# A recurrence and its projection as four diagonal 32x32 tiles, with attention stored in the order of the steps

## The chip, the core and the metric

The kernel runs on one core of a Trainium2 chip. TensorE multiplies matrices, VectorE (DVE in the profile) and ScalarE (ACT) work on elements, GpSimd (POOL) helps with small tiles, and SyncE (SP) issues transfers. The metric is the time of one execution on the device in microseconds (us); smaller is better.

## The reference

The input `x` has 16 images of 16x16 pixels and 32 channels. Three layers follow one another, each with a residual; the result has the shape of `x`. Cut to what matters:

```python
# layer 1: a 3x3 convolution gives an offset for each pixel; sample x there, bilinearly
x = x + conv_and_sample(group_norm(x), conv_W, conv_b)
t = x.reshape(16, 256, 32)                       # tokens
# layer 2: attention without weights
n = layer_norm(t)
t = t + softmax(n @ n.T / sqrt(32)) @ n
# layer 3: projection, batch norm over all tokens, then a recurrence over the 256 tokens
wx = layer_norm(t) @ W.T
wx = (wx - mean) * rsqrt(var + 1e-5) * gamma + beta
y = 0
for i in range(256):
    y = sigmoid(wx[:, i] + y @ V.T)
    ys[:, i] = y
out = t + ys
```

## The kernel before

**Layout.** The 128 partitions hold four images (`b` in a quad) by 32 channels; the 16 images make four quads (`q` = 0 to 3). The 32x32 matrices `W` and `V` stand four times on the diagonal of a 128x128 matrix that is zero elsewhere (`w_nat`, `v_nat`); `turn_weights` transposes both into `wv_t`. A product with `wv_t` thus treats all four images of a quad at once.

**The stages.** The group norm and the convolution (`convolve(q, dy)`) come first. Sixteen slots of the bilinear sampling follow. For each, TensorE spreads coordinates (`spread_coords`), ScalarE makes distances from them (`distances(slot, k)`, line 487) and VectorE turns half of them into weights (`negative_hats`, 1184); TensorE sums over columns (`inner_sums`, 746, 32x32 tiles), VectorE multiplies (`products(slot, i)`, 1192), and TensorE sums over rows (`outer_sums`, 763, tiles of 32 columns). `inner_sums` of a slot waits for both `products` of the slot before, as there is one pair of banks.

The attention goes quad by quad: `scores`, exponentials, `row_sums` (822), `attend` (835), then on VectorE `reciprocals` (1227), `scale_attention` (1232, it writes `attn`) and `add_residual` (1237, it writes `t2`). The second layer norm is `centre(1, q)` (784) on TensorE, `squares` (492) on ScalarE, `variance` (788) on TensorE, `root` (496 to 500) on ScalarE, and `normalise` (1209 to 1216) on VectorE, which writes `n2s`. `project(q)` (851) multiplies by W; two `statistics` (1241) read the projection.

**The recurrence.** A token's number is split into 64 chunks of 4 steps. All chunks run side by side, from a guessed state first, in four passes over the 4 steps (the first pass does two), each pass starting a chunk from the end of the chunk before it. So only 14 states follow one another instead of 256; a comparison at the end shows whether the passes agree. The work is split in two chains `c` of two quads. A step is: `lay_inputs` on VectorE (1376) writes the normalised input into PSUM; `recurrent` on TensorE (1027) adds V times the last state to it; `sigmoid_pass` on ScalarE (597) makes the new state. `lay_inputs` of a step waits for both chains' states of two steps before, since two PSUM banks alternate. In the last pass `out_states` (1036) transposes finished states into tokens, and `keep_result` (1387) adds `t2`'s tokens; it stands ahead of the next `lay_inputs` on VectorE.

`attn`, `t1` and PSUM hold tokens in natural order (chunk, then step); `t2`, `n2s` and the projection hold them by step, so that a step's columns lie together.

**What sets the order.** Every engine runs its own list of calls, written out by hand one after another, and waits on semaphores. An engine never goes past a call that waits. `keep_clock` (629) is a matmul of zeros that only keeps TensorE busy in the first 13 us.

## Time and profile before

| | us |
|---|---|
| median of three runs | 118.13 (118.08 to 118.18) |
| profiled execution | 118.23 |
| its span on the core | 115.8 |
| TensorE busy | 104.8 (90%) |
| VectorE busy | 90.1 (78%) |
| ScalarE busy | 74.1 (64%) |
| GpSimd busy | 18.3 (16%) |

The span is the profiler's time from the first to the last instruction; the execution's own time has 2.4 us more around it. The page gives sums and a strip of 40 slices. The table of windows gives busy time by stretch. The timeline lists instructions in order of time, merging neighbours of one line (x4 is four of them); PE rows are matmuls, PEld rows are their weight loads. An fp32 matmul appears as two loads and two matmuls, since fp32 is done in two passes. The chain of waits follows the work that ended last back to what released it. Busy shares are means over stages with different limits, so each stage has to be read by itself.

### The profile page before, as it was taken

How to read it: one execution, taken by the hardware profiler on the slowest of the kernel's cores; microseconds unless marked ns; L12 is line 12 of the kernel's file. 1: busy time of each engine (PE TensorE's matmuls, PEld its weight loads, DVE VectorE, ACT ScalarE, POOL GpSimd, SP SyncE). 2: the span in 40 equal slices, each digit the busy share in tenths (PEclk: the TensorE clock that was granted, in tenths of full speed). 3: DMA queues.
4: the chain of work that ended last, by engine and by line, in shares of the span. 5: the costliest groups of instructions: out<-in, count | busy, mean ns of one | idle time of the engine just before them, and what ended most of it. 6: DMA issues, size and time to landing. Idle time of an engine off the chain costs nothing.

```text
span 115.8 us, 3260 instructions
## 1 busy us (share of the span) xinstructions
PE 104.8 (90%) x1321; PEld 56.4 (49%) x1321; DVE 90.1 (78%) x190; ACT 74.1 (64%) x124; POOL 18.3 (16%) x47
## 2 busy tenths in 40 slices
PE   5999999999999999999999999999998779777950
PEld 2346764553343544434444354555664368555630
DVE  6339979638795895989799869499999997775663
ACT  4002650799689778899978796838854951666620
POOL 7885044479000000000000000000000001000000
PEclk9999999999999999999999999999999999999995
DMA  0456400000000000000000000000000000000044
GB/s 10 114 129 100 66 6 6 0 0 3 6 0 0 6 0 6 0 8 0 0 6 0 6 0 6 0 0 6 0 0 0 6 3 0 0 0 0 0 91 91
DMA packets 8181, 1.95 MB, mean 17 GB/s; under 512 B 7912, under 2 KB 7912, under 8 KB 8168
## 3 DMA queue, kind: packets, MB, share of 16 engines
q1 hardware_dynamic: 7640, 1.63, 6.9%
q8 instruction: 10, 0.16, 0.6%
q10 hardware_dynamic: 528, 0.13, 0.5%
q14 instruction: 3, 0.02, 0.1%
HBM read 1.23 MB, written 0.52 MB: 15 GB/s over the span
## 4 chain that ended last, share of the span: by engine, by line
issue 61%; PE 26%; ACT 6%; DVE 3%; POOL 3%; POOLq 1%; DVEq 0%
PE inner_bank L629 9%; PE pair_banks L1027 6%; PE sum_norm_banks L698 5%; POOL xb L427 3%; ACT ys L597 2%; ACT hats L487 2%; PE pair_banks L664 2%; PE inner_bank L1036 1%; ACT ends L597 1%; PE inner_bank L676 1%; PE inner_bank L654 1%; POOLq L62 1%; DVE pair_banks L1376 0%; PE pair_banks L708 0%; ACT xs L468 0%
## 5 line engine op out<-in xcount | busy, mean ns | idle before, releaser
L487 ACT ACTIVATE hats<-pair_banks,hat_mid 128x1024 f32<-128x1024 f32 x32 | 34.0, 1110 | 6.7 <-PE pair_banks L708 6.7
L1192 DVE SCALAR_TENSOR_TENSOR prod<-hats,inner_bank 128x512 f32<-128x512 f32 x32 | 20.7, 683 | 5.1 <-PE inner_bank L746 4.9
L746 PE MATMUL inner_bank<-hats,xb 32*32 32x256 f32 x512 | 17.5, 380 | 0.6 <-DVE prod L1192 0.5
L1184 DVE TENSOR_SCALAR hats<-hats 128x1024 f32<-128x1024 f32 x16 | 10.9, 689 | 3.2 <-ACT hats L487 3.2
L629 PE MATMUL inner_bank<-warm 128*128 128x512 f16 x35 | 11.1, 480 | 1.3 <-DVE warm L1070 1.3
L698 PE MATMUL sum_norm_banks<-xc,conv_wt 128*128 128x512 f32 x24 | 12.2, 618 | 0.0
L746 PEld LDWEIGHTS inner_bank<-hats,xb 32*32 32x32 f32 x512 | 7.8, 104 | 8.9 <-DVE prod L1192 4.8
L435 POOL TENSOR_TENSOR brstd<-bve,neg_half 128x1 f32<-128x1 f32 x1 | 0.6, 556 | 68.0 <-DVE bve L1363 68.0
L763 PE MATMUL sum_norm_banks<-prod,sum 128*32 128x256 f32 x128 | 9.8, 390 | 0.2 <-DVE prod L1192 0.2
L708 PE MATMUL pair_banks<-high,spread 32*128 32x256 f16 (+1 forms) x96 | 9.7, 310 | 0.0
L1376 DVE TENSOR_SCALAR pair_banks<-sum_norm_banks,gmv,bscale 128x256 f32<-128x256 f32 x13 | 7.1, 551 | 3.1 <-ACT ys L597 1.6
L1027 PE MATMUL pair_banks<-ys,wv_t 128*128 128x128 f32 x40 | 7.4, 307 | 1.9 <-ACT ys L597 1.4
L708 PE MATMUL pair_banks<-low,spread 32*128 32x256 f16 (+1 forms) x96 | 8.9, 303 | 0.0
L708 PEld LDWEIGHTS pair_banks<-high,spread 32*128 32x128 f16 x96 | 4.0, 91 | 8.1 <-issue 6.4
L597 ACT ACTIVATE ys<-pair_banks,gb 128x128 f32<-128x128 f32 x18 | 5.7, 366 | 2.9 <-PE pair_banks L1027 2.9
L1027 PEld LDWEIGHTS pair_banks<-ys,wv_t 128*128 128x128 f32 x40 | 5.5, 188 | 3.8 <-ACT ys L597 3.3
L451 ACT ACTIVATE sq<-xn 128x512 f32<-128x512 f32 x2 | 1.3, 630 | 9.4 <-DVE xn L1110 9.4
L629 PEld LDWEIGHTS inner_bank<-warm 128*128 128x128 f16 x35 | 4.0, 123 | 6.7 <-issue 3.9
L1227 DVE RECIPROCAL rden<-inner_bank 128x256 f32<-128x256 f32 x4 | 7.0, 1754 | 0.2
L427 POOL TENSOR_TENSOR xb<-xs,mask 128x128 f32<-128x128 f32 x16 | 6.5, 438 | 4.2 <-ACT xs L468 4.2
L698 PEld LDWEIGHTS sum_norm_banks<-xc,conv_wt 128*128 128x128 f32 x24 | 3.8, 189 | 3.7 <-issue 3.7
L763 PEld LDWEIGHTS sum_norm_banks<-prod,sum 128*32 128x32 f32 x128 | 2.6, 108 | 5.6 <-issue 3.6
(175 smaller groups left out, 174.8 us busy)
## 6 DMA issues: line engine op xcount, KB each, us to landing
xr<-in_x_dram SPq DMA_DIRECT2D x2, 256.0 KB
xt<-in_x_dram SPq DMA_DIRECT2D x8, 64.0 KB, 2.5
out_dram<-result SPq DMA_DIRECT2D x3, 128.0 KB, 2.1
wc<-in_L_conv_W_dram SPq DMA_DIRECT2D x2, 72.0 KB, 5.3
out_dram<-result ACTq DMA_DIRECT2D x1, 128.0 KB, 2.6
cb<-in_L_conv_b_dram SPq DMA_DIRECT2D x4, 0.1 KB, 2.8
w_nat<-in_L_ffn_W_dram SPq DMA_DIRECT2D x4, 4.0 KB, 1.7
v_nat<-in_L_ffn_V_dram SPq DMA_DIRECT2D x4, 4.0 KB, 1.6
```

The costliest lines, as they stand in the source:

```text
L427: pool.tensor_tensor(xb[:, slot, :, :, :], src, msk, ALU.mult).then_inc(xb_done, 1)
L487: act.activation(hats[:, slot % HBUF, k, :, :, :].rearrange("p h b m -> p (h b m)"), pair[1 - k][:, :], ACT.Abs, bias=hat_mid[:, 0:1]).the ...
L597: act.activation(states(k, s)[:, chain(c), :], pre(i if turn else 1, c).rearrange("p (q c) -> p q c", c=NCH), ACT.Sigmoid, bias=gb[:, 1:2] ...
L629: pe.matmul(G[1][:, :], warm[:, 0:P], warm[:, :], start=True, stop=True)
L698: ins = pe.matmul((RB if q == 0 else MA)[:, :], conv_wt[:, dy, :], xc[:, q * QB:(q + 1) * QB, dy:dy + HH, :].rearrange("p b r m -> p b (r ...
L708: return pe.matmul(pair[1 - k][:, half * 512 + i * n:half * 512 + (i + 1) * n], spread[rows, o, first:first + 8, :].rearrange("p c r -> p ...
L746: ins = pe.matmul(G[i][outs, :].rearrange("p (h b m) -> p h b m", h=2, b=2)[:, :, half, :], xb[rows, slot, j, :, :].rearrange("p c r -> p ...
L763: ins = pe.matmul(RB[j * C:(j + 1) * C, 0:T].rearrange("p (h m) -> p h m", h=2), sum16[:, j // 2, o, :], prod[:, slot % 2, j // 2, :, j % ...
L1027: return pe.matmul(dst, wv_t[:, 1, :], src, start=False, stop=True, skip_group_check=True)
L1184: dve.tensor_scalar(h, h, 1.0, 0.0, ALU.subtract, ALU.min).then_inc(hat_done, 1)
L1192: dve.scalar_tensor_tensor(out=prod[:, slot % 2, i].rearrange("p h b m -> p h (b m)"), in0=hats[:, slot % HBUF, 0, :, 2 * i:2 * i + 2, :]. ...
L1376: dve.tensor_scalar(dst.rearrange("p g (q c) -> p g q c", c=NCH), step_inputs(s).rearrange("p (g q) c -> p g q c", g=CHAINS), gmv[:, 0:1], ...
```

## The change

**Products.** `project` and `recurrent` issue four matmuls where they issued one. Each takes a 32x32 block of the diagonal of `wv_t`, the 32 partitions of one image, and writes 32 partitions of PSUM. What is multiplied by the zeros around the diagonal is left out. The semaphore is raised by the last of the four.

**Attention.** `scale_attention` writes `attn` in the order of the steps, so it writes with a stride where it wrote in a row; `add_residual` then reads `attn` in a row and only `t1` with a stride.

**Orders.** The lists of calls of TensorE, ScalarE and VectorE are written in another order in the stages up to the second layer norm; no call is added or dropped.

```diff
             def project(q):
                 pe.wait_ge(ln_done[1], q + 1)
-                pe.matmul(projected(q).rearrange("p (s c) -> p s c", s=CHUNK), wv_t[:, 0, :], n2s[:, :, q, :],
-                          start=True, stop=True).then_inc(wx_ready, 1)
+                for j in range(QB):
+                    r = slice(j * C, (j + 1) * C)
+                    ins = pe.matmul(projected(q)[r, :].rearrange("p (s c) -> p s c", s=CHUNK), wv_t[r, 0, r], n2s[r, :, q, :],
+                                    start=True, stop=True, skip_group_check=True)
+                ins.then_inc(wx_ready, 1)
...
-                return pe.matmul(dst, wv_t[:, 1, :], src, start=False, stop=True, skip_group_check=True)
+                for j in range(QB):
+                    r = slice(j * C, (j + 1) * C)
+                    ins = pe.matmul(dst[r], wv_t[r, 1, r], src[r], start=False, stop=True, skip_group_check=True)
+                return ins
...
-                dve.tensor_tensor(attn[:, q, :], G[0][:, 0:T], rden[:, q, :], ALU.mult).then_inc(attn_scaled, 1)
+                dve.tensor_tensor(attn[:, q, :].rearrange("p (s c) -> p c s", s=CHUNK), G[0][:, 0:T].rearrange("p (c s) -> p c s", s=CHUNK),
+                                  rden[:, q, :].rearrange("p (c s) -> p c s", s=CHUNK), ALU.mult).then_inc(attn_scaled, 1)
...
-                by_step = (t[:, q, :].rearrange("p (c s) -> p s c", s=CHUNK) for t in (attn, t1))
-                dve.tensor_tensor(t2[:, :, q, :], *by_step, ALU.add).then_inc(t_done[1], 1)
+                dve.tensor_tensor(t2[:, :, q, :], attn[:, q, :].rearrange("p (s c) -> p s c", s=CHUNK),
+                                  t1[:, q, :].rearrange("p (c s) -> p s c", s=CHUNK), ALU.add).then_inc(t_done[1], 1)
...
             row_sums(3)
+            centre(1, 1)
+            centre(1, 2)
             attend(3)
```

Three places show what the new lists do. In these rows `hats`, `ex` and `xb` are the exponentials, `n_tok` the tokens, `t` is `t1` or `t2`, and the brackets give the semaphores that an instruction waits for.

TensorE at the end of the attention, as a difference (line 822 is `row_sums`, 835 `attend`, 784 `centre`, 788 `variance`):

```order
 L835 MATMUL inner_bank<-hats,n_tok 32x256 x7
 L822 MATMUL inner_bank<-hats,ones 32x256 [waits rden_done,exp_done]
 L822 MATMUL inner_bank<-hats,ones 32x256 x7
+L784 MATMUL sum_norm_banks<-t,centre 128x256 [waits n1t_done,t2_done]
+L784 MATMUL pair_banks<-t,centre 128x256 [waits exp_done,t2_done]
 L835 MATMUL inner_bank<-hats,n_tok 32x256 [waits attn_scaled,n1t_done,exp_done]
 L835 MATMUL inner_bank<-hats,n_tok 32x256 x7
 L788 MATMUL sum_norm_banks<-ln_root,block 128x256 [waits ln2_squared]
```

The centrings of the second and third quad have moved ahead of the last `attend`; before, the first of them stood ahead of the last `row_sums`, the other behind the `variance`.

ScalarE at the same place, as a difference (512 is an exponential, 504 `copy_tokens`, 492 `squares`, 496 to 500 a `root`):

```order
 L492 ACTIVATE ln_root<-sum_norm_banks 128x256 [waits ln2_centred]
+L512 ACTIVATE hats<-pair_banks 128x1024 [waits score_ready] x2
 L504 ACTIVATE n_tok<-sum_norm_banks 128x256 [waits n1t_ready]
-L512 ACTIVATE hats<-pair_banks 128x1024 [waits score_ready] x2
+L492 ACTIVATE ln_root<-sum_norm_banks 128x256 [waits ln2_centred]
+L492 ACTIVATE ln_root<-pair_banks 128x256 [waits ln2_centred]
 L496 ACTIVATE ln_root<-sum_norm_banks,eps_ln 128x256 [waits ln2_var]
 L498 ACTIVATE ln_root<-ln_root 128x256 [waits ln2_log]
 L500 ACTIVATE ln_fix<-ln_root 128x256 [waits ln2_root]
-L492 ACTIVATE ln_root<-sum_norm_banks 128x256 [waits ln2_centred]
-L492 ACTIVATE ln_root<-pair_banks 128x256 [waits ln2_centred]
```

The squares of the second and third quad have moved ahead of the root of the first.

VectorE in the first slots of the sampling, before (1192 is `products`, 1179 `low_halves`, 1184 `negative_hats`, 1170 and 1175 `coordinates` and their clipping):

```order
L1192 SCALAR_TENSOR_TENSOR prod<-hats,inner_bank 128x512 [waits dist_done0,inner_ready]
L1179 TENSOR_TENSOR low<-coord,high 128x512 [waits high_done]
L1192 SCALAR_TENSOR_TENSOR prod<-hats,inner_bank 128x512 [waits inner_ready]
L1184 TENSOR_SCALAR hats<-hats 128x1024 [waits dist_done1] x2
L1170 TENSOR_TENSOR coord<-sum_norm_banks,grid 128x512 [waits conv_ready]
L1175 TENSOR_SCALAR coord<-coord 128x512 [waits coord_added]
```

The same place now, with line numbers six higher:

```order
L1185 TENSOR_TENSOR low<-coord,high 128x512 [waits high_done]
L1190 TENSOR_SCALAR hats<-hats 128x1024 [waits dist_done1]
L1198 SCALAR_TENSOR_TENSOR prod<-hats,inner_bank 128x512 [waits dist_done0,inner_ready]
L1198 SCALAR_TENSOR_TENSOR prod<-hats,inner_bank 128x512 [waits inner_ready]
L1176 TENSOR_TENSOR coord<-sum_norm_banks,grid 128x512 [waits conv_ready]
```

The halving that stood between the two products of a slot now stands ahead of both. At the start of the kernel, VectorE's `grid_points`, `double_spread` and `turn_sums` have moved behind the last `normalise_columns`, and TensorE's `columns(1)` behind `variances(1)`; in the sampling TensorE's `inner_sums(1)` has moved behind `spread_coords(3, 1)` and `spread_coords(2, 0)`, and ScalarE's `distances(2, 1)` behind `distances(1, 0)`.

## Rows read from the trace of the kernel before

**Rows 1.** The page: TensorE's granted clock in 40 slices of the span, in tenths.

```profile
PEclk9999999999999999999999999999999999999995
```

**Rows 2.** Table of windows: stretch, its length, busy us of each engine, clock.

```profile
10.00:70.00 60.00, 58.89 (x930) 29.03 (x936) 49.12 (x92) 45.70 (x63) 9.65 (x20) 1.00 0.05 8
```

**Rows 3.** Timeline of the sampling: start, length, engine, line, operation, idle before.

```profile
26.44 1.11 ACT L487 ACTIVATE hats<-pair_banks,hat_mid 128x1024 f32<-128x1024 f32 x1 [0.21 <-PE pair_banks L708]
...
28.53 1.10 PE L746 MATMUL inner_bank<-hats,xb 32*32 32x256 f32 x32 [0.20 <-DVE prod L1192]
...
30.27 0.69 DVE L1179 TENSOR_TENSOR low<-coord,high 128x512 f16<-128x512 f32 x1
...
37.29 0.69 DVE L1184 TENSOR_SCALAR hats<-hats 128x1024 f32<-128x1024 f32 x1
```

**Rows 4.** Timeline of the end of the attention, all engines.

```profile
85.39 1.07 PE L822 MATMUL inner_bank<-hats,ones 128*32 128x256 f32 x16
...
87.26 0.70 PE L788 MATMUL sum_norm_banks<-ln_root,block 128*128 128x256 f32 x2
...
87.79 0.59 PE L784 MATMUL pair_banks<-t,centre 128*128 128x256 f32 x2
88.31 0.42 DVE L1232 TENSOR_TENSOR attn<-inner_bank,rden 128x256 f32<-128x256 f32 x1
88.42 0.38 ACT L492 ACTIVATE ln_root<-pair_banks 128x256 f32<-128x256 f32 x1 [1.82 <-PE pair_banks L784]
...
89.31 0.43 DVE L1209 SCALAR_TENSOR_TENSOR n2s<-sum_norm_banks,ln_root 128x256 f32<-128x256 f32 x1
```

**Rows 5.** Groups of instructions: the residual; busy us, mean ns, idle before.

```profile
L1237 DVE TENSOR_TENSOR t<-attn,t 128x256 f32<-128x256 f32 x4 | 2.6, 656 | 0.1
```

**Rows 6.** Timeline of TensorE: one `outer_sums`, four tiles; the last projection.

```profile
44.37 0.64 PE L763 MATMUL sum_norm_banks<-prod,sum 128*32 128x256 f32 x8
...
94.07 0.70 PE L851 MATMUL sum_norm_banks<-n2s,wv_t 128*128 128x256 f32 x2 [0.54 <-DVE n2s L1216]
```

**Rows 7.** Instructions of a line: count, shortest, median and longest in ns.

```profile
L822 PE MATMUL inner_bank<-xb,ones x16: 379/379/379, 74.1 to 74.8; 128*32 128x256 f32 x16
...
L1027 PE MATMUL pair_banks<-ys,wv_t x40: 275/275/377, 98.7 to 110.6; 128*128 128x128 f32 x40
```

**Rows 8.** Chain of waits: start, length, work; one step of the recurrence.

```profile
102.45 0.50 PE pair_banks L1027 x2
...
102.97 0.38 ACT ends L597
```

**Rows 9.** Timeline of the recurrence's last steps, all engines.

```profile
107.18 0.56 PEld L1027 LDWEIGHTS pair_banks<-ends,wv_t 128*128 128x128 f32 x4 [0.39 <-ACT ends L597]
...
107.70 0.63 ACT L597 ACTIVATE ys<-pair_banks,gb 128x128 f32<-128x128 f32 x2 [0.32 <-PE pair_banks L1027]
...
108.12 0.75 PE L1027 MATMUL pair_banks<-ys,wv_t 128*128 128x128 f32 x4 [0.20 <-ACT ys L597]
108.37 0.55 DVE L1376 TENSOR_SCALAR pair_banks<-sum_norm_banks,gmv,bscale 128x256 f32<-128x256 f32 x1 [0.39 <-ACT ys L597]
108.60 0.25 PEld L1036 LDWEIGHTS inner_bank<-ident,ys 128*128 128x128 f32 x2
...
109.07 0.56 PEld L1027 LDWEIGHTS pair_banks<-ys,wv_t 128*128 128x128 f32 x4 [0.21 <-ACT ys L597]
...
109.13 0.42 DVE L1387 TENSOR_TENSOR result<-inner_bank,t_tok 128x256 f32<-128x256 f32 x1 [0.21 <-PE inner_bank L1036]
109.47 0.54 DVE L1376 TENSOR_SCALAR pair_banks<-sum_norm_banks,gmv,bscale 128x256 f32<-128x256 f32 x1
...
110.13 0.52 PEld L1027 LDWEIGHTS pair_banks<-ys,wv_t 128*128 128x128 f32 x4 [0.33 <-ACT ys L597]
```

**Rows 10.** Timeline of TensorE in the sampling: 32x32 tiles, then a convolution.

```profile
35.55 1.09 PE L746 MATMUL inner_bank<-hats,xb 32*32 32x256 f32 x32
36.58 0.70 PE L698 MATMUL sum_norm_banks<-xc,conv_wt 128*128 128x512 f32 x1
```

More of the change, by code:

```diff
@@ L528, in _ @@
             copy_images(1)
+            distances(1, 0)
             distances(2, 1)
             high_halves(1)
-            distances(1, 0)
             distances(3, 1)
@@ L540, in _ @@
             distances(5, 0)
+            high_halves(2)
+            distances(6, 0)
             distances(7, 1)
-            distances(6, 0)
             distances(8, 1)
@@ L548, in _ @@
             root(0, 0)
+            distances(10, 1)
             distances(9, 0)
-            distances(10, 1)
-            copy_tokens(0)
             high_halves(3)
@@ L554, in _ @@
             distances(10, 0)
+            copy_tokens(0)
+            distances(12, 1)
             squares(0, 1)
-            distances(12, 1)
             distances(11, 0)
@@ L563, in _ @@
             distances(14, 1)
+            squares(0, 2)
             distances(14, 0)
-            squares(0, 2)
             distances(15, 1)
@@ L863, in _ @@
             keep_clock(1)
-            columns(0)
-            means(1)
             keep_clock(1)
@@ L869, in _ @@
             keep_clock(1)
+            means(1)
+            columns(0)
             variances(0)
@@ L875, in _ @@
             keep_clock(1)
-            columns(1)
+            keep_clock(1)
             token_columns(0)
@@ L879, in _ @@
             variances(1)
+            columns(1)
             convolve(0, 0)
@@ L896, in _ @@
             convolve(2, 1)
-            inner_sums(1)
             spread_coords(3, 1)
             spread_coords(2, 0)
+            inner_sums(1)
             convolve(2, 2)
-            outer_sums(0)
-            outer_sums(1)
             spread_coords(4, 1)
@@ L917, in _ @@
             spread_coords(6, 0)
+            outer_sums(2)
+            outer_sums(3)
             convolve(3, 2)
@@ L929, in _ @@
             inner_sums(7)
+            spread_coords(10, 1)
             spread_coords(9, 0)
-            spread_coords(10, 1)
             outer_sums(6)
+            inner_sums(8)
             outer_sums(7)
-            inner_sums(8)
-            tokens(0)
             spread_coords(11, 1)
             spread_coords(10, 0)
-            centre(0, 1)
+            tokens(0)
             inner_sums(9)
@@ L942, in _ @@
             spread_coords(11, 0)
+            centre(0, 1)
             inner_sums(10)
@@ L945, in _ @@
             outer_sums(9)
+            spread_coords(13, 1)
             spread_coords(12, 0)
@@ L948, in _ @@
             outer_sums(10)
-            spread_coords(13, 1)
             spread_coords(13, 0)
             tokens(1)
+            inner_sums(12)
             outer_sums(11)
-            inner_sums(12)
             spread_coords(14, 1)
@@ L957, in _ @@
             inner_sums(13)
-            outer_sums(12)
+            variance(0, 2)
             spread_coords(15, 1)
             spread_coords(15, 0)
+            outer_sums(12)
             inner_sums(14)
-            variance(0, 2)
             scores(0, 0)
@@ L977, in _ @@
             scores(2, 1)
+            attend(1)
             row_sums(1)
-            attend(1)
-            tokens(3)
             centre(1, 0)
@@ L984, in _ @@
             row_sums(2)
+            variance(1, 0)
+            tokens(3)
             attend(2)
-            variance(1, 0)
+            row_sums(3)
             centre(1, 1)
-            row_sums(3)
+            centre(1, 2)
             attend(3)
             variance(1, 1)
-            centre(1, 2)
             variance(1, 2)
@@ L1247, in _ @@
             group_centre(1)
-            grid_points()
             group_square_sums(1)
@@ L1251, in _ @@
             normalise_columns(0)
-            double_spread()
+            normalise_columns(1)
             group_root(1)
-            centring()
-            normalise_columns(1)
             normalise_columns(2)
             normalise_columns(3)
+            turn_sums()
+            double_spread()
+            grid_points()
             coordinates(0)
@@ L1261, in _ @@
             coordinates(1)
+            negative_hats(0)
             clip_coordinates(1)
-            negative_hats(0)
             negative_hats(1)
-            turn_sums()
             products(0, 0)
             products(0, 1)
+            low_halves(1)
+            negative_hats(2)
             products(1, 0)
-            low_halves(1)
             products(1, 1)
-            negative_hats(2)
+            coordinates(2)
             negative_hats(3)
-            coordinates(2)
-            clip_coordinates(2)
             products(2, 0)
             products(2, 1)
+            negative_hats(4)
+            negative_hats(5)
+            clip_coordinates(2)
+            centring()
             products(3, 0)
-            negative_hats(4)
             products(3, 1)
-            negative_hats(5)
-            add_samples(0)
+            negative_hats(6)
             low_halves(2)
@@ L1305, in _ @@
             negative_hats(11)
+            split_tokens(0)
+            negative_hats(12)
             products(10, 0)
             products(10, 1)
-            negative_hats(12)
             normalise(0, 1, n1[:, 1, :])
```

41 lines of the change are left out of this document (19 added, 22 removed).

## The prediction

> **What bounds the kernel now.** Three views in turn. The page and the table of windows first: from 10 to 70 us TensorE is busy for 58.89 of 60 us at full clock [rows 1, 2], so in the convolution and sampling stages TensorE itself is the limit and 1.11 us of idle time is all that a better order can return there. The timeline next: from 85 to 94 us TensorE waits, and VectorE works without a break from the last reciprocal (ahead of the 88.31 row) through `scale_attention`, `add_residual` and four normalisations [rows 4]. Last the chain of waits: from 98.7 us on it is one strict alternation of a recurrent product (0.50) and a sigmoid (0.38) [rows 8], with a short handover after each; two steps last from 107.18 to 109.07 [rows 9], so one takes 0.945 us. There are 13 such steps and nothing in them overlaps the next one of its own chain. This last stage is where the change puts its new tiles.
>
> **The sum's base.** The profiled execution took 118.23 us (span 115.8, so 2.4 outside it). The median of the three runs is 118.13, 0.10 less; I add the terms to 118.23 and take 0.10 off at the end.
>
> **Part 1: the recurrent product.** One 128x128 fp32 product is two weight loads and two passes; now it is four 32x32 tiles, thus eight and eight. First the price of one product. Before: start to end 0.50, 0.49 without the handover. After: the nearest row has four tiles of 32 columns started together (`outer_sums`, 128x32, moving 256 columns), which take 0.64 from the first start to the last end [rows 6]. They move 256 columns, ours 128. The later pass of a product takes 379 ns with 256 columns and 275 with 128 [rows 7], so 0.104 less for each of two passes: 0.64 - 0.21 = 0.43. The saving is 0.06 a product: the array is not faster, but the first passes no longer wait for a load of 128 columns. The ends are 0 (the tiles' extra instructions cost what the loads save) and 0.08.
>
> If only this chain counted, a step would be 0.885. It doesn't, because VectorE lays the inputs two steps ahead. Follow it [rows 9]: the product that starts at 107.18 leads to the second chain's sigmoid, which ends at 108.33 (107.70 + 0.63). `lay_inputs` starts at 108.37 and ends at 108.92. Where the product waits for it alone, at 110.13 after a laying that ends at 110.01, the handover is 0.12, so the product of two steps later could start at 109.04. It started at 109.07. **The spare time of that second path is only 0.03 us over two steps.** Two steps along it take 1.15 + 0.04 + 0.55 + 0.12 = 1.86; the faster product shortens it once, by 0.06, to 1.80, so a step is 0.90, not 0.885. The product of 108.12 is the eleventh, so ten intervals lie before it: 10 x 0.945 = 9.45 becomes 0.885 + 9 x 0.90 = 8.985, a gain of 0.46.
>
> In the last pass the product alternates with `out_states`, transposes on the full 128x128 array. Now the tile form changes twice a step. Where the form changes in this trace, as from 32x32 to 128x128 at 36.58, the next starts 0.06 before the earlier ones end (35.55 + 1.09 = 36.64) [rows 10]; with one form the transposes' loads begin at 108.60, 0.27 before the products' end at 108.87 (108.12 + 0.75) [rows 9]. After, the second chain's product starts 0.27 behind the first and ends at 0.27 + 0.43 = 0.70, so the transposes start 0.64 after the step's start instead of 0.48: 0.16 later. Who waits for that: the transposes release `keep_result` (109.13), which stands ahead of `lay_inputs` (109.47) on VectorE, which releases the last product (110.13). So 0.16 is paid once, ahead of the last step; that step's own product is 0.06 faster. Recurrence: -0.46 + 0.16 - 0.06 = **-0.36**, with ends 0 and -0.75 (12 links at 0.06 and nothing else).
>
> The Trainium skill, "TensorEngine Tiling (Array Packing)", Key Properties, says that a change of the tiling mode drains TensorE. The rows at 35.55 and 36.58 agree. Without that rule and those rows the transposes would cost nothing, and the sum would be 0.16 lower.
>
> **Part 2: the projection.** `project` is split alike. The first three products hide under VectorE's normalisations; the fourth is waited for by the second `statistics`. It takes 0.70 [rows 6]; four tiles with 256 columns took 0.64. **-0.06.**
>
> **Part 3: attention scaled into step order.** `scale_attention` (0.42) now writes with a stride of 64 elements [rows 4], and `add_residual` (0.66 on average) reads one strided operand instead of two [rows 5]. No row has either form. The ends for each are these two rows, 0.42 without and 0.66 with strides, so the pair lies between 0.84 and 1.32, against 1.08 now. I take it as unchanged: an addition with one strided operand left is nearest to its own row, and a multiplication whose reads stay as they are to its own. Only the last of the four quarters lies on the path, as TensorE's `row_sums` cover the others: **0**, ends -0.2 and +0.4 (the upper one counts two more quarters in which VectorE would come a little late for the reciprocal).
>
> The Trainium skill, "SBUF — State Buffer", has 16-byte lines in SBUF and a penalty whenever an access crosses into a new one, so a stride of four fp32 values costs on each element; by that rule alone neither form here would be at its 0.42, and the pair would be at the upper end, 1.32. The rows agree as far as the addition's 0.66 against the multiplication's 0.42.
>
> **Part 4: the order in the attention stage.** TensorE's list now has both `centre(1, 1)` and `centre(1, 2)` between `row_sums(3)` and `attend(3)`. Work it out from [rows 4]: `row_sums(3)` starts at 85.39, as it still waits for the same reciprocal, and ends at 86.46; the first centring starts 0.07 before that, 86.39; the second 0.53 later (the distance 87.26 to 87.79), 86.92; `attend(3)` after its 0.59, 87.51, and with the 1.07 that `row_sums` of the same form took it ends at 88.58. Before, it was long done when the reciprocal let `scale_attention(3)` start at 88.31; now that waits for `attend(3)` and starts at 88.62. Everything behind it on VectorE follows without a gap, so **+0.3** passes to the end. On ScalarE `root(1, 0)` now stands behind `squares(1, 2)`; that centring comes earlier too, and the 1.82 us that ScalarE idled before 88.42 take up the root, so I cost the move at nothing; if that cover fails, it is one more 0.4. Ends: 0 (the centrings run in the shadow of a late reciprocal) and +0.7.
>
> **Part 5: the other orders.** The start: fillers are as many as before (35), TensorE is the limit there, and `variances(1)` ahead of `columns(1)` only lets ScalarE and VectorE finish earlier, which is used up by constants (`turn_sums`, `double_spread`, `grid_points`) that now stand ahead of `coordinates(0)`: 0. In the sampling loop two inserts leave the pairs of `products`: `low_halves(1)` at 30.27 and `negative_hats(4)` at 37.29, about 0.6 each [rows 3]; both delayed the next `inner_sums`. Against it, `inner_sums(1)` now stands behind `spread_coords(3, 1)`, which waits for `distances(2, 1)`, and ScalarE has `distances(1, 0)` ahead of that: the 26.44 row moves back by 1.0, ending at 28.56, plus 0.55 for the spreading: 29.1 instead of 28.53, so +0.6. Since TensorE's work is the same, only its 1.11 us of idle time can come back. I take **-0.2**; ends -1.1 and +0.6.
>
> **Sum.** 118.23 - 0.36 - 0.06 + 0 + 0.3 - 0.2 = 117.91; less 0.10 for the median: **117.8 us**.
>
> **Rivals.**
> 1. *The second path has more room, and the order pays.* If laying is no limit (a shorter handover when nothing else is waited for) and the loop gives half of its idle time: recurrence -0.6, loop -0.6, attention +0.2: 117.1. For it: the 0.12 handover was seen only at the one late laying. Against it: 0.03 is very little room.
> 2. *The orders eat it.* Attention at +0.7 with the pair at its upper end (+0.2 on the path), loop +0.2, recurrence -0.3: 118.13 + 0.75 = 118.9 at worst; at half of it 118.4. For it: two places are worked out above as waits. Against: the loop's inserts are gone.
> 3. *Slower, by the clock.* The granted clock is full until about 113 us and ends at half, the 1.2 level [rows 1], after TensorE stopped. During the recurrence it was full with products over all 128 rows; four diagonal tiles use a quarter of the array's cells. If the chip counts those, the clock falls within the recurrence. Each pass of 128 columns (0.104) doubles, so +0.21 a product; with ten steps at that level +2.1, thus 119.9. It decides from the first two steps on: a fall in the last step costs 0.2. For it: no stretch of the trace has these tiles alone. Against it: the loop's 32x32 tiles hold the clock, though in other company.
> 4. *The change doesn't do what it says*: if the four tiles run one after another, a product takes over 1 us and the kernel 8 us more. The `outer_sums` row excludes it but for a few per cent.
>
> **Chances.** Forecast 0.50 (117.4 to 118.1), first rival 0.15, second 0.22, third and fourth 0.13. What this kernel's measurement can tell from no change is about 0.2%, here 0.24 us. Faster (under 117.89): 0.37 of the forecast's 0.50, and rival 1: 0.52. Slower (over 118.37): 0.11 of rival 2, 0.13 and a little of the forecast's tail: 0.25. Same: 0.23. The range for 8 in 10 leaves out the clock's case and the far end of the first rival: 117.0 to 118.8.
>
> **What will show it.** A link in the chain of waits at 0.44 product and 0.90 a step, with the product released by VectorE's laying rather than by the sigmoid; `out_states` 0.64 behind its step; `scale_attention(3)` released by `attend(3)`, at 0.42 or 0.66; full clock up to the end of the recurrence. The forecast is wrong if the step stays at 0.945 (tiles save nothing), comes to 0.885 (no second path), or if the loop's end moves by over 0.6.

## The result and the profile after

The changed kernel takes **118.88 us** (median of 4 runs, 118.71 to 118.98), the kernel before, on the same chip, 118.16 (118.08 to 118.21): a ratio of 1.0060 with a 95% interval of 1.0043 to 1.0078, so 0.7 us slower. 117.8 had been forecast. The profiled execution took 118.94 us, its span is 116.44 (115.83 before).

Where the 0.61 us of span came from, stretch by stretch along the path, profiled execution against profiled execution:

| stretch | forecast | measured |
|---|---|---|
| start, loop and three quarters of the attention, up to the last reciprocal (86.52, now 86.56) | -0.2 | +0.04 |
| from there to `scale_attention(3)` (88.31, now 88.60) | +0.3 | +0.24 |
| `scale_attention(3)` and `add_residual(3)` | 0 | +0.19 |
| normalisations, projection, statistics, up to the first product | -0.06 | -0.05 |
| recurrence: first product to last sigmoid (98.66 to 110.66, now 99.09 to 110.87) | -0.36 | -0.21 |
| from the last sigmoid to the end of the span | 0 | **+0.40** |

The first row has two parts. The first reciprocal of the attention starts at 75.31 for 75.38, so start and loop gained 0.07. The third quarter then lost 0.11: from its reciprocal to the last one 3.14 us pass (83.42 to 86.56) for 3.03 (83.49 to 86.52).

The timeline of the changed kernel at the end of the attention stage answers to [rows 4] (columns: start us, us, engine, line, operation and, in brackets, the idle time before it with what ended it):

```profile
85.33 1.07 PE L822 MATMUL inner_bank<-hats,ones 128*32 128x256 f32 x16
85.35 0.63 DVE L1238 TENSOR_TENSOR attn<-inner_bank,rden 128x256 f32<-128x256 f32 x1 [0.17 <-PE inner_bank L835]
...
86.33 0.70 PE L784 MATMUL sum_norm_banks<-t,centre 128*128 128x256 f32 x2
86.56 1.76 DVE L1233 RECIPROCAL rden<-inner_bank 128x256 f32<-128x256 f32 x1
86.87 0.59 PE L784 MATMUL pair_banks<-t,centre 128*128 128x256 f32 x2
87.39 1.07 PE L835 MATMUL inner_bank<-hats,n_tok 128*32 128x256 f32 x16
...
88.60 0.61 DVE L1238 TENSOR_TENSOR attn<-inner_bank,rden 128x256 f32<-128x256 f32 x1 [0.28 <-PE inner_bank L835]
...
89.24 0.62 DVE L1243 TENSOR_TENSOR t<-attn,t 128x256 f32<-128x256 f32 x1
89.78 0.42 DVE L1215 SCALAR_TENSOR_TENSOR n2s<-sum_norm_banks,ln_root 128x256 f32<-128x256 f32 x1
```

Both centrings (L784) stand ahead of `attend(3)` (L835), which ends at 88.46; the reciprocal was done at 88.32, and VectorE waits 0.28 for `attend(3)`. Then the multiplication takes 0.61 where it took 0.42. The third quarter shows the same in small: its multiplication waits 0.17 for `attend(2)`, which now stands behind `variance(1, 0)` and `tokens(3)`, and takes 0.63. Over all four quarters the two groups answer to [rows 5], with 424 ns for the multiplication before:

```profile
L1243 DVE TENSOR_TENSOR t<-attn,t 128x256 f32<-128x256 f32 x4 | 2.5, 635 | 0.1
L1238 DVE TENSOR_TENSOR attn<-inner_bank,rden 128x256 f32<-128x256 f32 x4 | 2.5, 617 | 0.5 <-PE inner_bank L835 0.4
```

The recurrence, same view, against [rows 9]:

```profile
107.38 0.67 PE L1032 MATMUL pair_banks<-ends,wv_t 32*32 32x126 f32 x16 [0.26 <-ACT ends L597]
107.61 0.55 DVE L1383 TENSOR_SCALAR pair_banks<-sum_norm_banks,gmv,bscale 128x256 f32<-128x256 f32 x1 [0.38 <-ACT ends L597]
107.85 0.63 ACT L597 ACTIVATE ys<-pair_banks,gb 128x128 f32<-128x128 f32 x2 [0.28 <-PE pair_banks L1032]
108.28 0.41 PEld L1032 LDWEIGHTS pair_banks<-ys,wv_t 32*32 32x32 f32 x16 [0.50 <-ACT ys L597]
...
108.52 0.55 DVE L1383 TENSOR_SCALAR pair_banks<-sum_norm_banks,gmv,bscale 128x256 f32<-128x256 f32 x1 [0.35 <-ACT ys L597]
...
108.88 0.20 PEld L1042 LDWEIGHTS inner_bank<-ident,ys 128*128 128x128 f32 x2 [0.20 <-issue]
...
109.25 0.37 PEld L1032 LDWEIGHTS pair_banks<-ys,wv_t 32*32 32x32 f32 x16 [0.17 <-ACT ys L597]
...
109.70 0.54 DVE L1383 TENSOR_SCALAR pair_banks<-sum_norm_banks,gmv,bscale 128x256 f32<-128x256 f32 x1
...
110.36 0.40 PEld L1032 LDWEIGHTS pair_banks<-ys,wv_t 32*32 32x32 f32 x16 [0.34 <-ACT ys L597]
```

The laying of 107.61 ends at 108.16, and the product starts 0.12 later, at 108.28: here VectorE releases it, as forecast; this is so at every other step, and at the steps between the product starts 0.05 after its own chain's sigmoid. But ten intervals (99.09 to 108.28) take 9.19, thus 0.919 a step, not 0.90; before they took 9.46 (98.66 to 108.12).

The end is what no term had foreseen. The line of the stores (durations of one issue, shortest, median and longest, and the time from issue to landing), in the kernel before and then in the changed one:

```profile
L328 SPq DMA_DIRECT2D out_dram<-result x3: 375/404/508, 110.5 to 112.3; - x3
DMA to landing us min/median/max: 2.0/2.2/2.6
```

```profile
L328 SPq DMA_DIRECT2D out_dram<-result x3: 405/541/2052, 110.8 to 113.3; - x3
...
DMA to landing us min/median/max: 2.4/3.0/3.4
```

One issue took 2.05 us. It is the second, of 111.20; the third, which `result` had allowed at 112.47, follows at 113.30. The transfers of the same stretch, 109 to 113 us in 40 slices, show a second kind of traffic:

```profile
GB/s 0 0 0 0 0 0 0 0 0 0 0 0 0 0 0 0 0 0 0 0 0 0 0 164 0 0 5 169 228 207 205 207 169 39 0 0 0 0 8 8
...
q1 hardware_dynamic: 501, 0.12, 14.3%
q8 instruction: 1, 0.02, 2.3%
```

Queue 8 carries instructions: one packet of 16 KB that starts at 111.38 and takes 1.45 us. While it lasts the first store's data pass, and then, from 112.4 to 112.8, nothing. On the page it has 10 packets in the kernel before, and now (packets, MB, share):

```profile
q8 instruction: 12, 0.20, 0.7%
```

In both kernels one comes at about every 250 instructions of TensorE (201 to 328 of its records lie between two packets, 250 to 257 in the mean), so the code is taken to be TensorE's; e4 and e6 below move the packets by changing TensorE's list alone. The tiles made TensorE's list 360 instructions longer: (26 products + 4 projections) x 12. Up to `again`, the result of the last comparison, nothing is lost: from the last step's first sigmoid to its start 3.42 us pass in the changed kernel (110.87 to 114.29) and 3.42 before (110.66 to 114.08). Then TensorE's register load of `again` takes 0.78 (0.49 before), and the branch behind it 0.46 (0.35): 0.30 + 0.11 is the 0.40 of the table. The late stores run beside that load. In the table of windows (the last three columns are TensorE's clock, the share of time in which the transfer engines are busy, and GB/s) the stretch of the load in the changed kernel, then before:

```profile
114.48:115.26 0.78, 0.00 (x0) 0.00 (x0) 0.00 (x0) 0.00 (x0) 0.00 (x0) 0.50 0.99 210
```

```profile
114.27:114.76 0.49, 0.00 (x0) 0.00 (x0) 0.00 (x0) 0.00 (x0) 0.00 (x0) 0.50 0.25 53
```

Of the twelve experiments below only e10 has a share of 0.99 there, and its register load takes 0.69; in the other eleven the share is at most 0.55 and the load takes 0.48 to 0.49.

### The profile page after: what moved, and what is told of

Same layout as the page of the kernel before. It is cut to its first block, busy times and chain, and to the rows that moved or that the text cites. A ratio compares the mean times of both kernels' runs of the same rounds, so it can differ in the third digit from the quotient of the medians.

```text
span 116.4 us, 3620 instructions
## 1 busy us (share of the span) xinstructions
PE 103.2 (89%) x1501; PEld 52.3 (45%) x1501; DVE 90.4 (78%) x190; ACT 74.3 (64%) x124; POOL 19.2 (16%) x47
## 4 chain that ended last, share of the span: by engine, by line
issue 59%; PE 19%; POOL 6%; DMA 5%; ACT 4%; DVE 3%; POOLq 1%; DVEq 0%
POOL xb L427 6%; PE pair_banks L1032 6%; DMA xr<-in_x_dram 5%; PE sum_norm_banks L698 4%; PE inner_bank L629 3%; ACT ys L597 2%; PE pair_banks L664 2%; PE inner_bank L1042 1%; ACT ends L597 1%; DVE gn_sum L1112 1%; PE inner_bank L654 1%; PE inner_bank L676 1%; PE sum_norm_banks L638 1%; ACT xs L468 1%; POOLq L62 1%
## 5 line engine op out<-in xcount | busy, mean ns | idle before, releaser
L629 PE MATMUL inner_bank<-warm 128*128 128x512 f16 x35 | 9.4, 426 | 1.3 <-DVE warm L1076 1.3
L1032 PE MATMUL pair_banks<-ys,wv_t 32*32 32x128 f32 x160 | 6.5, 275 | 2.3 <-ACT ys L597 1.8
L427 POOL TENSOR_TENSOR xb<-xs,mask 128x128 f32<-128x128 f32 x16 | 7.3, 493 | 5.0 <-ACT xs L468 5.0
L1032 PEld LDWEIGHTS pair_banks<-ys,wv_t 32*32 32x32 f32 x160 | 3.4, 103 | 5.2 <-ACT ys L597 4.0
L1185 DVE TENSOR_TENSOR low<-coord,high 128x512 f16<-128x512 f32 x4 | 3.0, 758 | 2.7 <-ACT high L476 2.7
```

The lines of the kernel that those rows point to most:

```text
L427: pool.tensor_tensor(xb[:, slot, :, :, :], src, msk, ALU.mult).then_inc(xb_done, 1)
L629: pe.matmul(G[1][:, :], warm[:, 0:P], warm[:, :], start=True, stop=True)
L1032: ins = pe.matmul(dst[r], wv_t[r, 1, r], src[r], start=False, stop=True, skip_group_check=True)
```

## Experiments

Each was timed against the kernel before on one chip; the ratio is to that. "Tail" is the time from the last step's first sigmoid to the end of the span, less TensorE's last branch, which took 0.22 to 0.47 from kernel to kernel, with a load of code near it or without: 5.17 - 0.35 = 4.82 before, 5.57 - 0.46 = 5.11 in the changed kernel.

| run | median us | ratio, 95% interval | tail | load of code in 107 to 115 us |
|---|---|---|---|---|
| changed kernel | 118.88 | 1.0060, 1.0043 to 1.0078 | 5.11 | 111.38 |
| e1 tiles alone | 118.02 | 0.9985, 0.9969 to 1.0001 | 5.28 | 112.15 |
| e2 scaling alone | 118.41 | 1.0014, 1.0002 to 1.0025 | 4.82 | - |
| e3 orders alone | 118.51 | 1.0033, 1.0020 to 1.0045 | 4.85 | - |
| e4 less code | 118.45 | 1.0021, 1.0007 to 1.0036 | 4.81 | - |
| e5 e4, old attention order | 118.04 | 0.9982, 0.9973 to 0.9990 | 4.82 | - |
| e6 more code, earlier | 119.41 | 1.0107, 1.0088 to 1.0126 | 4.82 | 110.39 |
| e7 before + 104 instructions | 118.58 | 1.0033, 1.0021 to 1.0045 | 4.76 | - |
| e8 tiles in the recurrence alone | 118.05 | 0.9989, 0.9980 to 0.9998 | 4.82 | - |
| e9 e8, laying in halves | 117.80 | 0.9969, 0.9959 to 0.9980 | 4.86 | 111.31 |
| e10 tiles of 64x64 | 117.96 | 0.9976, 0.9965 to 0.9988 | 4.96 | 110.82 |
| e11 before + 108 instructions | 118.43 | 1.0022, 1.0005 to 1.0039 | 4.85 | 108.63 |
| e12 the gains together | 117.84 | 0.9964, 0.9950 to 0.9977 | 4.88 | - |

### The tail: e4, e1, e6, e7, e11

**e4**, the changed kernel with three projections whole, where TensorE waits for VectorE anyway:

```diff
 def project(q):
     pe.wait_ge(ln_done[1], q + 1)
+    if q < QUADS - 1:
+        pe.matmul(projected(q).rearrange("p (s c) -> p s c", s=CHUNK), wv_t[:, 0, :], n2s[:, :, q, :],
+                  start=True, stop=True).then_inc(wx_ready, 1)
+        return
     for j in range(QB):
```

> The changed kernel with the first three of four projections as one product over 128 rows each again: 36 TensorE instructions fewer, in a place where TensorE waits for VectorE anyway (each of these projections ends before the next normalisation does). LOADED CODE: the piece that was loaded at 111.38 us comes due 36 instructions later, behind the last result product: no load between 108 and 115 us, store issues near 0.5, the tail as before: 118.88 - 0.40 = 118.45. RIVAL (the tail is long for another reason, such as the drains between tile forms or the time at which the stores start): 118.9, the tail as in the changed kernel.

Measured 118.45, as the loaded code wanted. The stores are those of the kernel before, and in 109 to 113 us there is no queue 8:

```profile
L328 SPq DMA_DIRECT2D out_dram<-result x3: 372/404/508, 110.6 to 112.3; - x3
...
DMA to landing us min/median/max: 2.0/2.2/2.6
```

```profile
GB/s 0 0 0 0 0 0 0 0 0 0 0 0 0 0 0 0 0 0 0 0 0 0 0 0 0 131 241 230 182 205 210 241 231 223 210 218 218 85 0 0
...
q1 hardware_dynamic: 1056, 0.26, 30.5%
```

The recurrence, its drains and its last step are the same as in the changed kernel (11.27 us from the first sigmoid to the last step's in both); only 36 instructions are gone, and with them the load, 0.30 us of tail and 0.11 of the branch. The rival, a tail from the drains, is out. That the branch belongs to the load is not shown: it took 0.46 or 0.47 in e6 and e12, which have no load among the stores, and 0.24 in e9, which has one.

**e1**, the kernel before with the two hunks of the tiles (`project`, `recurrent`):

```diff
-return pe.matmul(dst, wv_t[:, 1, :], src, start=False, stop=True, skip_group_check=True)
+for j in range(QB):
+    r = slice(j * C, (j + 1) * C)
+    ins = pe.matmul(dst[r], wv_t[r, 1, r], src[r], start=False, stop=True, skip_group_check=True)
+return ins
```

> The kernel before with the diagonal tiles in the recurrent product and the projection alone; orders and attention as before. Two theories. LOADED CODE: the changed kernel's tail is 0.40 us longer because TensorE's list grew (sixteen instructions a product for four) and one more piece of it, 16 KB, is loaded at 111.38 us, while the result is stored; the second store's issue took 2.05 us there for 0.51 before. This kernel has the same long list, so the load falls on the stores again: recurrence -0.2 (a step 0.915 for 0.945), tail +0.4, together 118.16 + 0.2 = 118.3 to 118.4, with a store issue of over 1 us. RIVAL, TAIL BY CHANCE OR BY THE ORDERS: without the new orders the stores are issued as before, and the tiles bring their 0.2 to 0.3: 117.9, all store issues near 0.5.

118.02, between the two. The load came again, but at 112.15, when the last issues had started (111.93); no issue was long, and the data landed late instead. SP's own wait for the landing, which is not in the list of the kernel before, became the end:

```profile
L328 SPq DMA_DIRECT2D out_dram<-result x3: 372/405/509, 110.3 to 111.9; - x3
...
DMA to landing us min/median/max: 2.4/2.8/3.7
```

```profile
SPq L367 <- DMA out_dram<-result: 1.0, 1, 1.0
```

The twelve executions spread from 117.69 to 118.47, with the profiled one at the top, so the load seems not to hurt each time. By the runs e1 is no slower than e8 below, which has the same tiles in the recurrence and no load there (ratios 0.9985 and 0.9989); only the profiled execution shows a price.

**e6**, **e7** and **e11** lengthen TensorE's list without the tiles' help, by splitting its first fillers of 512 columns into four pieces: 16 in the changed kernel (e6), 17 and one in halves (e7) or all 18 (e11) in the kernel before.

```diff
-keep_clock(WARM - 4)
+keep_clock(WARM - 4 - 16)
+for _ in range(16):
+    for a in range(0, 512, P):
+        pe.matmul(G[1][:, a:a + P], warm[:, 0:P], warm[:, a:a + P], start=True, stop=True)
```

> The changed kernel with 16 of TensorE's idle fillers at the very start split into four pieces each: 96 instructions more, the same columns. Which engine rows read the same everywhere else. LOADED CODE BY PLACE: what hurts is where the load falls, not how many there are. The piece of 16 KB that was loaded at 111.38 comes due 96 instructions earlier, near 108.5 us, and is over before the first store at 110.75: tail as before, 118.88 - 0.4 = 118.45. RIVAL, LONGER CODE COSTS BY ITSELF (TensorE waits for its own instructions, or any load in the recurrence costs): 118.9 or more. RIVAL, TAIL FOR ANOTHER REASON: 118.9.

> The kernel before, all its work and orders, with fillers at the start split so that TensorE's list is 104 instructions longer: the disputed cost by itself. Counted from the traces, loads come at about every 256th instruction, and the next boundary now lies some 15 instructions before the last one that TensorE runs, as in the changed kernel. LOADED CODE: a load between 110.5 and 112.5 us, a store issue of 1 to 2 us or a landing after 115.2, and 118.17 + 0.2 to 0.5 = 118.4 to 118.7. RIVAL (the tail belongs to the tiles or orders): 118.17, stores as before.

> The kernel before with all 18 fillers of the first block split into four, 108 TensorE instructions more: the boundary at a 256th instruction now lies some 19 instructions before the last that TensorE runs, 4 more than in the run with 104 (in whose profiled execution, 118.00, no load came near the end, while six others took 118.41 to 118.76). LOADED CODE: with the boundary safely inside, the load is in the profile, between 110.3 and 112.5 us, a store's issue or landing is over 0.4 us late, and all executions take 118.4 to 118.8. RIVAL (the six slow executions had another cause): no load near the end, or a load without a late store, and 118.2.

At the end these three answer only in part. In e6 the load came at 110.39, ahead of the first store at 111.89, the issues stayed at 0.38 to 0.51 and the tail is 4.82, not 5.11. That is what the place of the load should do. In e7 the profiled execution had no load near the end and took 118.00. In e11 the load came at 108.63, earlier than I wanted, and the tail is 4.85; its expectation failed. So a load that is over before the stores costs nothing at the end in the two profiles that have one (tails 4.82 and 4.85; without any load 4.76 to 4.88).

But e6 took 119.41, which fits no expectation: its last reciprocal starts at 87.70 for 86.56, and in e11 it starts at 87.08 for 86.52. This is the load's work too. The extra instructions bring the first load of code forward, from 19.28 us in the kernel before and 23.62 in the changed one to 11.79 in e6, 11.64 in e7 and 11.95 in e11, among the transfers of the inputs. There one issue of a parameter takes 1.39, 1.60 and 1.46 us for 0.42 to 0.50, and the last piece of `xt`, the input as tokens, lands at 14.68, 13.93 and 14.59, for 13.09 to 13.53 in the other eleven traces. `token_columns` on TensorE (line 654) waits for it. TensorE's own work ahead of it is not late: line 645 starts at 12.06 in e6 and at 12.11 in the changed kernel. The changed kernel, then e6:

```profile
12.32 0.42 SPq L354 DMA_DIRECT2D v_nat<-in_L_ffn_V_dram  x1
...
13.66 1.06 PE L654 MATMUL inner_bank<-ident,xt 128*128 128x128 f32 x8
```

```profile
12.25 1.39 SPq L354 DMA_DIRECT2D v_nat<-in_L_ffn_V_dram  x1
...
14.81 1.06 PE L654 MATMUL inner_bank<-ident,xt 128*128 128x128 f32 x8 [1.10 <-DMA xt<-in_x_dram]
```

Here the load cost 1.14 us; in e11 the wait is 0.40, and in e7's profile TensorE comes to `token_columns` at 14.07 anyway and waits for nothing. The other six executions of e7 took 118.41 to 118.76; a landing as late as in e11 would make that, but no trace shows it.

### The parts: e2, e3, e5

**e2** has the two hunks of `scale_attention` and `add_residual` alone:

```diff
-dve.tensor_tensor(attn[:, q, :], G[0][:, 0:T], rden[:, q, :], ALU.mult)
+dve.tensor_tensor(attn[:, q, :].rearrange("p (s c) -> p c s", s=CHUNK), G[0][:, 0:T].rearrange("p (c s) -> p c s", s=CHUNK),
+                  rden[:, q, :].rearrange("p (c s) -> p c s", s=CHUNK), ALU.mult)
```

> The kernel before with scale_attention writing in step order and add_residual reading so, and nothing else. If the pair's price is a sum on VectorE's path: multiplication 0.42 to 0.61, addition 0.63 to 0.62 for the last quarter, +0.17: 118.33; both statistics 0.17 later (94.98 for 94.81). If the strided write is hidden by TensorE (as in the prediction, where the pair stays at 1.08): 118.16. No piece of code is loaded near the end under either.

The ratio is 1.0014, 0.17 us (0.02 to 0.30); the second statistics end at 95.73 for 95.50. The strided write is not hidden.

**e3** has the new orders of TensorE, ScalarE and VectorE alone (the diff ahead without its four hunks of computation):

```diff
+            attend(1)
             row_sums(1)
-            attend(1)
...
+            variance(1, 0)
+            tokens(3)
             attend(2)
-            variance(1, 0)
+            row_sums(3)
             centre(1, 1)
-            row_sums(3)
+            centre(1, 2)
             attend(3)
```

> The new orders of all three engines alone: products over 128 rows and attention as before. If attend(3) behind two centrings is what starts the last quarter late: scale_attention(3) at 88.6 for 88.3, the loop within 0.1 of before, tail as before: 118.16 + 0.3 - 0.05 = 118.4. Rival: the orders gain in the loop what they lose behind it, or the reciprocal comes late anyway: 118.1 to 118.2.

1.0033, 0.39 us. The last multiplication waits for `attend(3)`, from the reciprocal's end at 88.00 to 88.38; the third quarter loses nothing here (3.04 us between the reciprocals), nor in e2 (3.02), so its 0.11 needs the late `attend(2)` and the longer multiplication together (3.15 in e4, 3.13 in e6).

**e5** is e4 with that part of TensorE's list, and the places of `copy_tokens(3)` and `root(1, 0)` on ScalarE, as before (the diff above the other way round).

> The run with less code (first three projections whole again, 118.45 us, ratio 1.0021 to before) with TensorE's and ScalarE's order of the attention stage put back: row_sums and attend ahead of the centrings, root(1, 0) ahead of squares(1, 1). If attend(3) behind two centrings is the cost of the orders: scale_attention(3) starts within 0.05 of the reciprocal's end instead of 0.2 to 0.4 after it, 118.45 - 0.3 = 118.1 to 118.2. Rival: the new orders cost their +0.39 elsewhere (start, loop): 118.4 to 118.5.

0.9982 against 1.0021 of e4: 0.46 us for the order of one stage, with an uncertainty of some 0.2 from the two intervals. The reciprocal (ends at 88.02) and the multiplication touch again, while e4 waits as the changed kernel did. From e5, then e4:

```profile
86.25 1.77 DVE L1237 RECIPROCAL rden<-inner_bank 128x256 f32<-128x256 f32 x1
88.06 0.59 DVE L1242 TENSOR_TENSOR attn<-inner_bank,rden 128x256 f32<-128x256 f32 x1
```

```profile
86.39 1.75 DVE L1237 RECIPROCAL rden<-inner_bank 128x256 f32<-128x256 f32 x1
88.42 0.61 DVE L1242 TENSOR_TENSOR attn<-inner_bank,rden 128x256 f32<-128x256 f32 x1 [0.28 <-PE inner_bank L835]
```

### The tiles and the second path: e8, e9, e10

**e8** is e1 with the projections whole; **e10** has, in its place, two tiles of 64x64 (`range(QB // 2)`, slices of 2 * C). **e9** is e8 with the laying split by chain:

```diff
-dve.tensor_scalar(dst.rearrange("p g (q c) -> p g q c", c=NCH), step_inputs(s).rearrange("p (g q) c -> p g q c", g=CHAINS),
-                  gmv[:, 0:1], bscale[:, 0:1], ALU.subtract, ALU.mult).then_inc(inputs_laid, 1)
+for c in range(CHAINS):
+    if i > 2:
+        dve.wait_ge(state_done[c], i - 1)
+    dve.tensor_scalar(dst[:, c].rearrange("p (q c) -> p q c", c=NCH), step_inputs(s)[:, chain(c)],
+                      gmv[:, 0:1], bscale[:, 0:1], ALU.subtract, ALU.mult).then_inc(inputs_laid, 1)
...
-if c == 0:
-    pe.wait_ge(inputs_laid, i)
+pe.wait_ge(inputs_laid, 2 * i - 1 + c)
```

> The kernel before with the tiles in the recurrent product alone, projections whole: 312 TensorE instructions more than before, 48 fewer than in the run with tiles only (118.02), so that no load falls due before the end. If the tiles are worth 0.31 and the load took 0.13 of it there: 117.85 to 117.9, steps at 0.915, all stores near 0.5, landed by 114.6. Rival: the projection's tiles gave a good part of that gain, or the load cost nothing there: 118.0 to 118.1.

> The run with tiles in the recurrent product alone (118.05 us; 0.9989 of before), with lay_inputs in two halves of 128 columns, one for each chain, each behind the sigmoid of its own chain. SECOND PATH: there the product starts 0.12 after a laying's end in every step, a step 0.915; two steps along that path are 0.50 + 0.63 + 0.04 + 0.55 + 0.12 = 1.84. With halves (about 0.3 each) the first chain's laying is ready some 0.5 earlier, so only product, sigmoid and handover count: if these take the predicted 0.885, twelve steps give 0.3 to 0.4 us: 117.7. RIVAL, CHAIN: the product saves only 0.03, as the handover to ScalarE grew from 0.04 to 0.06, and the chain itself takes 0.42 + 0.49 = 0.91: step 0.905 to 0.915, 118.0, no gain.

> The kernel before with the recurrent product as two diagonal tiles of 64x64 in place of one of 128x128 or four of 32x32; projections whole. If the saving comes from shorter weight loads (128 columns 0.19, 32 columns 0.10 each), two tiles lie between: product 0.45 to 0.47 for 0.49, step 0.925 to 0.93, 118.0 to 118.1. If it comes from having few instructions, two tiles beat four: step 0.90, 117.9. If a tile's form brings nothing: 118.2.

e8: 118.05, at the rival's figure: without a load the tiles are worth 0.13 (0.02 to 0.24) by the runs and, from first product to last sigmoid, 0.2 us by its trace. e9 gains 0.24 more, but not as the second path wanted. Its steps, from the timeline:

```profile
104.97 0.74 PE L1029 MATMUL pair_banks<-ys,wv_t 32*32 32x128 f32 x16 [0.17 <-ACT ys L597]
...
105.46 0.69 ACT L597 ACTIVATE ys<-pair_banks,gb 128x128 f32<-128x128 f32 x2 [0.22 <-PE pair_banks L1029]
105.87 0.74 DVE L1378 TENSOR_SCALAR pair_banks<-sum_norm_banks,gmv,bscale 128x128 f32<-128x128 f32 x2 [0.17 <-ACT ys L597]
...
105.88 0.74 PE L1029 MATMUL pair_banks<-ys,wv_t 32*32 32x128 f32 x16 [0.17 <-ACT ys L597]
```

With the laying far off the path a step is 0.907 (nine of them, 99.53 to 107.70): 0.49 from product to sigmoid and 0.42 back. The chain itself takes 0.907, not 0.885. The laying held it up by 0.01 a step, 0.10 in ten; the first step gave 0.13, as 1.16 us lie between the sigmoid of the guess and the next, for 1.29 in e8. e10 gives 0.9976 with a third of the added code, its steps 0.915 (99.61 to 107.85); that lies between its first two figures and decides for neither. Its load fell at 110.82 and made an issue 1.61 long, as in the changed kernel, yet its tail is 4.96. So in these profiles a load among the stores cost 0.14 (e10), 0.29 (changed kernel) or 0.46 (e1), and nothing in e9, whose issue of 1.05 left the tail at 4.86 where e12, with the same laying and no load, has 4.88.

**e12** joins e9's laying, tiles of 32 (of 64 in the last pass, for less code), the old attention stage and the new order of start and loop.

> What gained, put together: recurrent product as four 32x32 tiles before the last pass and two of 64x64 in it (64 instructions fewer there, and a form nearer to the transposes), laying in two halves, projections whole, attention scaled as before and in the order of before on TensorE and ScalarE, the changed kernel's order at the start and in the loop. If the parts add: split laying run -0.37 to before, orders of start and loop about -0.1 (the run with the attention order put back has -0.21 where tiles and scaling explain -0.05 to -0.1), no load near the end: 118.2 - 0.45 = 117.7 to 117.8, ratio 0.996. Rival: the orders of start and loop bring nothing that repeats: 117.85, as the split laying alone. Rival: the mixed tile forms cost at the last pass: 117.9 or more.

117.84, ratio 0.9964 (0.9950 to 0.9977): it and e9 beat both kernels, by 0.4 and 1.0 us, and the new order of start and loop adds nothing that can be measured.

## Why the prediction was wrong, step by step

**What bounds the kernel**: that each stage has its own limit held. That the stores and what lies behind the last sigmoid stay as they are was never said, but the sum takes it so: a term put at nothing without a reason. It measured +0.40, and there lies the largest error.

**Part 1, recurrent product.** The mechanism held, the size did not. On TensorE a product takes 0.42 to 0.45 from first start to last end, with 0.43 forecast, for 0.49. But ScalarE then starts 0.06 after that end, 0.04 before, so a link saves 0.03, not 0.06. The second path binds as drawn: two steps along it take 1.84, against 1.80. Ten intervals gained 0.27 and not 0.46. The drain in the last pass is there but smaller: the transposes start 0.60 after their step (108.28 to 108.88) where 0.64 was forecast and 0.48 [rows 9] stood, so 0.12 later and not 0.16; they start 0.07 before the products' end, 0.27 before it in the kernel before. The rule of the Trainium skill, "TensorEngine Tiling (Array Packing)", Key Properties, that a change of mode drains TensorE, agrees with that.

**Part 2, projection.** From its start to the second statistics it takes 0.71 for 0.74 (94.07 to 94.81, now 94.53 to 95.24): -0.03 of the -0.06.

**Part 3, "I take it as unchanged".** This step failed. The pair takes 1.25 and not 1.08. I let the strided write count as nothing and the addition's second strided read as the whole; in fact one strided operand, read or write, makes either instruction 0.62 to 0.64, and a second one only 0.66. The cover was missing too: e2 puts 0.17 on the path, and "only the last of the four quarters lies on the path" failed where the order made the third late as well, by 0.11. The Trainium skill, "SBUF — State Buffer", Specifications (TRN2), whose rule on 16-byte lines gave 1.32 in the prediction, was the nearer of the two.

**Part 4, order of the attention stage.** The wait for `attend(3)` is right in mechanism and price: 88.60 against the forecast 88.62. The wait for `attend(2)` was not in it. e5 confirms the place and makes the whole order of the stage 0.46 by the runs.

**Part 5.** `inner_sums(1)` moved to 29.21 (29.1 forecast). The gain of start and loop is there as a mean, -0.18: the first reciprocal starts at 75.19 in the five profiled runs with the new order and at 75.37 in the six with the old one and the start left alone. Single profiles scatter by 0.2, and the changed kernel's has 0.07; e12 against e9 shows no gain by the runs.

**The step that is missing.** The extra instructions were costed as work of TensorE, and they are also code that has to be loaded. At 0.40 us, the branch included, it is about the difference between e4 (118.45) and what was measured; the step that failed here is the unstated nothing behind the last sigmoid. The Trainium skill, "Runtime: NRT & Kernel Launch", Instruction fetch mechanics, has the instruction memory refilled in 16 KiB blocks of 256 instructions, at a cost "mostly hidden". The trace agrees with the size, and with the cost for the loads inside the loop, where TensorE is idle for 1.11 of 60 us [rows 2]; for those among transfers it differs: 0.29 us at the end of the changed kernel, 1.14 at the start of e6.

**Rivals.** The second, that the orders eat the gain, came nearest: its worst case of 118.9 is the measured time. That is luck. It has the attention at +0.7 and the loop at +0.2, which measured +0.24 and -0.07; only the pair's +0.2 came as it says. The 0.11 of the third quarter and the 0.40 behind the last sigmoid are in none of its terms. The third is out, as the page's strip of the granted clock is full (the 2.4 GHz level) in 39 of its 40 slices of 2.9 us, up to 113.5 us, behind the recurrence:

```profile
PEclk9999999999999999999999999999999999999995
```

The fourth is out: 0.45 a product.

**What stays open**: why an issue waits while code is loaded, why the register load takes longer beside full transfers, what sets the length of the last branch, and how often a load among the stores costs its price in executions that were not profiled.

## What to carry to other kernels

When an edit turns one instruction into many, count the instructions of that engine's whole list, find the loads of code in the trace (an instruction queue of its own), and see what each one will meet once the list is longer, the early ones too: among transfers that something waits for it can cost more than the edit gains (0.4 us here at the end, 1.14 in e6 at the start), and taking 36 needless instructions out of a waiting stretch was worth 0.4 us. An instruction of this kind with one strided operand pays nearly the full price, so moving a stride from a read to a write saves nothing unless it leaves a form with none. Before a link is made faster, split the handover from the work: only the work got shorter here.

## What was not expected of the hardware

- Loads of TensorE's code, 16 KB each at about 250 instructions, lay unseen in the loop. Among transfers they made one issue long, 2.05 us for 0.51 in the changed kernel, 1.61 in e10 and 1.05 in e9, and 1.39 to 1.60 for 0.42 to 0.50 at the start of e6, e7 and e11; the last landing came 0.9 us later in the changed kernel (115.71 for 114.83 us) and 1.15 later for `xt` in e6 (14.68 for 13.53).
- A register load of one value took 0.48 to 0.49 us, and 0.69 and 0.78 in the two profiles in which the transfer engines were busy for 0.99 of it.
- 256 fp32 elements in each of 128 partitions on VectorE: 0.42 us with no strided operand, 0.62 with one strided write, 0.64 with one strided read, 0.66 with two reads.
